# A token list made per batch, expert matrices divided during the cross stage, and first loads and stacks in halves

### What does this kernel compute?

```python
x = _layernorm(x + _L0_attn_ref(x, Wq, Wk, Wv, Wo), axis=-1)
x = _layernorm(x + _L0_xattn_ref(x, ctx_1024, xWq, xbq, xWk, xbk), axis=-1)
x = _layernorm(x + _L0_ffn_ref(x, gate_w, W, atoms, expert_atom_weights, importance, mask_idx), axis=-1)
...
        logits = jnp.clip(xt @ gate_w.T, -50.0, 50.0)
        top_w, top_idx = jax.lax.top_k(logits, TOP_K)
        rw = jax.nn.softmax(top_w, axis=-1)
        deltas = jax.nn.softmax(expert_atom_weights, axis=-1) @ atoms
        weighted = deltas * jax.nn.sigmoid(importance)
        rows = mask_idx // H
        cols = mask_idx % H
        vals = jnp.einsum('tk,tks->ts', rw, weighted[top_idx])
        xg = xt[:, cols]
        contrib = jax.ops.segment_sum((xg * vals).T, rows, num_segments=H)
        out = xt @ W.T + contrib.T
```

### Which lines change?

The matrices get places of their own beside the buffers of the cross stage (`Matrices`), and 14 of the 16 pieces are loaded and divided at chosen steps of it: high parts on ScalarE, low parts on GpSimd. The last two follow in the expert stage. The list is made batch by batch, with a fixed region of 2048 places for every expert; the last batch's marks are on VectorE, the others on GpSimd. In the expert stage the used tiles of the regions are picked out by a one-hot matmul. For room, the cross stage has one buffer instead of two for the attention's outputs and for the divided maps, and three instead of two for the rows of x. The first weights and the first inputs come in halves, the low part of the value weights is shared by GpSimd and VectorE, and the first round's stacks come in halves of four heads, with its scores in that order. Cut to its core:

```diff
+S_AT = ((167, 183), (125, 141), (48, 0), (109, 77))
+RAW_AT = (40, 44, 64, 68)
+EARLY = 3 * PIECES + 2
+class Matrices:
+    def __init__(self, nc, ctx, arena):
+        sem = lambda name: ctx.enter_context(nc.semaphore(name))
+        self.hi = [arena.at(f"s_hi{k}", [P, E, D], F32R, hi * KB) for k, (hi, lo) in enumerate(S_AT)]
+        self.lo = [arena.at(f"s_lo{k}", [P, E, D], F32R, lo * KB) for k, (hi, lo) in enumerate(S_AT)]
+        self.raw = [arena.at(f"s_raw{i}", [P, ROWS_S * E], F32, at * KB) for i, at in enumerate(RAW_AT)]
+        self.loaded = [sem(f"s_in{i}") for i in range(len(RAW_AT))]
+        self.hi_done, self.lo_done, self.lo_last = sem("s_hi_done"), sem("s_lo_done"), sem("s_lo_last")
+    def slot(self, n):
+        return n % (2 if n < PIECES else 4)
...
+    def load(self, sp, s_dram, n):
+        same = [m for m in range(n) if self.slot(m) == self.slot(n)]
+        if same:
+            sp.wait_ge(self.lo_done, same[-1] + 1)
+        sp.dma_start(self.raw[self.slot(n)][:], self.rows(s_dram, n)).then_inc(self.loaded[self.slot(n)], 16)
+    def high(self, act, n):
+        same = [m for m in range(n + 1) if self.slot(m) == self.slot(n)]
+        act.wait_ge(self.loaded[self.slot(n)], 16 * len(same))
+        act.activation(self.piece(self.hi, n), self.source(n), ACT.Copy).then_inc(self.hi_done, 1)
+    def low(self, eng, n, done):
+        eng.wait_ge(self.hi_done, n + 1)
+        eng.tensor_tensor(self.piece(self.lo, n), self.source(n), self.piece(self.hi, n).bitcast(F32), ALU.subtract).then_inc(done, 1)
...
+        if r == 0:
+            s_items = [(i, a) for half in range(2) for i in range(TILES) for a in ((half,) if i == 0 else (2 * half, 2 * half + 1))]
...
-                for src, repeat, first in ((0, 3, 0), (1, 2, 3), (2, 1, 5)):
-
-                    rows = slice(first * DK, (first + repeat) * DK)
-                    sp.dma_start(k_st[rows, r % STACKS], parts_dram[1, r, 0:repeat].rearrange("a (d h) t -> d a h t", d=DK)
-                                 ).then_inc(k_stacked[r % STACKS], 16)
-                    sp.dma_start(q_st[rows, r % STACKS], parts_dram[0, r, src].rearrange("(d h) t -> d h t", d=DK).unsqueeze(1)
-                                 .broadcast_to([DK, repeat, HR, T])).then_inc(q_stacked[r % STACKS], 16)
+                for hs in (slice(0, HR),) if r else (slice(0, HR // 2), slice(HR // 2, HR)):
+                    k_in, q_in = (first_stacked, first_stacked) if hs.stop < HR else (k_stacked[r % STACKS], q_stacked[r % STACKS])
+                    for src, repeat, first in ((0, 3, 0), (1, 2, 3), (2, 1, 5)):
+                        rows = slice(first * DK, (first + repeat) * DK)
+                        sp.dma_start(k_st[rows, r % STACKS, hs], parts_dram[1, r, 0:repeat].rearrange("a (d h) t -> d a h t", d=DK)[:, :, hs]
+                                     ).then_inc(k_in, 16)
+                        sp.dma_start(q_st[rows, r % STACKS, hs], parts_dram[0, r, src].rearrange("(d h) t -> d h t", d=DK)[:, hs].unsqueeze(1)
+                                     .broadcast_to([DK, repeat, hs.stop - hs.start, T])).then_inc(q_in, 16)
...
-            for i, w in enumerate((wq_t, wk_t, wv_t)):
+            for n, h in enumerate(HALVES):
+                sp.dma_start(w_raw[:, 0, h], wq_t.rearrange("(k p) n -> p k n", p=P)[:, h]).then_inc((first_in, w_loaded[0])[n], 16)
+                sp.dma_start(x_raw[:, h], x_t[0].rearrange("(k p) t -> p k t", p=P)[:, h]).then_inc((first_in, x_loaded)[n], 16)
+            for i, w in ((1, wk_t), (2, wv_t)):
...
+                    pool.wait_ge(w_hi_done, 3)
+                    pool.tensor_tensor(w_lo[:, 2, HALVES[1]], w_raw[:, 2, HALVES[1]], w_hi[:, 2, HALVES[1]].bitcast(F32), ALU.subtract).then_inc(const_done, 1)
...
-            for i in range(3):
+            for n, h in enumerate(HALVES):
+                act.wait_ge((first_in, w_loaded[0])[n], (32, 16)[n])
+                act.activation(w_hi[:, 0, h], w_raw[:, 0, h], ACT.Copy).then_inc((first_hi, w_hi_done)[n], 1)
+                act.wait_ge((first_in, x_loaded)[n], (32, 16)[n])
+                act.activation(x_hi[:, h], x_raw[:, h], ACT.Copy).then_inc((first_hi, x_hi_done)[n], 1)
+            for i in (1, 2):
...
+    for b in range(B - 1):
+        plan += turned("x1_t", b) + turned("o_t", b + 1)
+        plan += [("rank", b - 1)] if b else []
+        plan += rows("mix", b) + ([("list", b - 1)] if b else []) + turned("a_t", b + 1) + rows("o_proj", b + 1)
         plan += turned("x2_t", b) + [("logit", b)] + energies(b + 2)
+        plan += [("logit_t", b)] if b + 2 < B else []
+    b = B - 1
+    mix = rows("mix", b)
+    plan += turned("x1_t", b) + [("logit_t", b - 1), mix[0], ("rank", b - 1)] + mix[1:] + [("list", b - 1)]
+    plan += turned("x2_t", b) + [("logit", b), ("logit_t", b), ("rank", b), ("list", b)]
     return plan
...
+    last = B - 1
+    loads_at = {("a_t", 0, 0): (0, 1), ("x1_t", 0, 0): (2, 3), ("mix", 1, 0): (4, 5), ("o_proj", last, 0): (6, 7), ("mix", last, 0): (8, 9),
+                ("logit", last): (10, 11), ("rank", last): (12, 13)}
+    highs_at = {("o_proj", 0, 0): (0, 1), ("mix", 0, 0): (2, 3), ("o_proj", last, 0): (4, 5), ("mix", last, 0): (6, 7), ("mix", last, 2): (8, 9),
+                ("logit", last): (10, 11), ("rank", last): (12, 13)}
+    lows_at = {("o_proj", 0, 0): (0, 1), ("mix", 0, 0): (2, 3), ("o_proj", last, 0): (4, 5), ("mix", last, 0): (6,), ("x2_t", last, 0): (7, 8, 9),
+               ("logit", last): (10, 11)}
+    marks_at = {("mix", 1, 0): 0, ("mix", 2, 0): 1, ("mix", last, 2): 2}
...
+        def mark(eng, b, m):
+            for i in range(TILES):
+                eng.tensor_scalar(marks[b][0][m][:, i], g.i128[:], lane[:, b, m, i:i + 1], None, ALU.is_equal)
+                ins = eng.tensor_scalar(marks[b][1][m][:, i], g.i128[:], tile_of[:, b, m, i:i + 1], g.token[:, TILES * b + i:TILES * b + i + 1],
+                                        ALU.is_equal, ALU.mult)
+            ins.then_inc(marked, 1)
...
+                for n in loads_at.get(step, ()):
+                    if n < 2:
+                        sp.wait_ge(w_lo_done, 3)
+                    if n == 6:
+                        ob, on = bank_of[("o_t", last, KC - 1)]
+                        sp.wait_ge(full[ob], on + 1)
+                    s.load(sp, s_dram, n)
...
+                for n in lows_at.get(step, ()):
+                    if n == 2 * PIECES:
+                        pool.wait_ge(t_lo_done, KC * (turn_no[("o_t", last)] + 1))
+                        pool.wait_ge(w_lo_done, 4)
+                    s.low(pool, n, s.lo_done)
+                if step in marks_at:
+                    mb = marks_at[step]
+                    pool.wait_ge(ranked, mb + 1)
+                    if mb:
+                        lb, ln = bank_of[("list", mb - 1)]
+                        pool.wait_ge(full[lb], ln + 1)
+                    for m in range(2):
+                        mark(pool, mb, m)
...
+                for n in highs_at.get(step, ()):
+                    if n in (PIECES, 2 * PIECES):
+                        done = (("a_t", last, KC - 1), ("o_t", last, KC - 1)) if n == PIECES else (("o_proj", last, TILES - 1),)
+                        for last_read in done:
+                            lb, ln = bank_of[last_read]
+                            act.wait_ge(full[lb], ln + 1)
+                    s.high(act, n)
...
+                if kind == "rank":
+                    own = slice(TILES * b, TILES * (b + 1))
+                    dve.wait_ge(full[bank], nth + 1)
+                    link(dve.tensor_copy(tot[:], ps[bank][:, P:P + TILES * E].rearrange("p (i e) -> p e i", e=E)))
+                    link(dve.tensor_tensor_scan(run[:].rearrange("p e i -> p (e i)"), keep[:].rearrange("p e i -> p (e i)"),
+                                                tot[:].rearrange("p e i -> p (e i)"), 0.0, ALU.mult, ALU.add))
...
+                    for m in range(2):
+                        link(dve.tensor_tensor(prod[:], rank[:], g.hot[:, m, own], ALU.mult))
+                        link(dve.tensor_reduce(g.slot_f[:, m, own], prod[:], AX.X, ALU.add))
+                    link(dve.tensor_copy(g.slot_i[:, :, own], g.slot_f[:, :, own]))
...
+                    if b == last:
+                        dve.wait_ge(ranked, B)
+                        for m in range(2):
+                            mark(dve, b, m)
+                if kind == "list":
+                    if b == last:
+                        dve.tensor_tensor(g.gap[:], g.top[:, :, 1], g.top[:, :, 0], ALU.subtract)
+                    dve.wait_ge(full[bank], nth + 1)
+                    if b:
+                        dve.wait_ge(listed, b)
+                        dve.tensor_tensor(g.list_t[:], ps[bank][:, 0:P], g.list_t[:], ALU.add).then_inc(listed, 1)
+                    else:
+                        dve.tensor_copy(g.list_t[:], ps[bank][:, 0:P]).then_inc(listed, 1)
...
+                if kind == "rank":
```

(152 more changed lines are left out.)

295 lines of the change are left out of this document (132 added, 163 removed).

### Where does the old version spend its time?

One profiled execution on the slowest core, in us unless ns is written; L12 is line 12 of the kernel. 1 busy time (PEld: TensorE's weight loads), 2 busy tenths in 40 slices (PEclk: granted clock), 3 DMA queues, 4 the chain that ended last, 5 costly groups with the idle time before them and its releaser, 6 DMA issues. The chain is left out here.

```text
span 907.2 us, 14129 instructions
## 1 busy us (share of the span) xinstructions
PE 701.4 (77%) x4773; PEld 530.7 (58%) x4773; DVE 547.5 (60%) x1829; ACT 337.9 (37%) x590; POOL 188.9 (21%) x185
## 2 busy tenths in 40 slices
PE   4669999989999999998758789899502599999200
PEld 3546676667666667664447677777402488888100
DVE  5467766775656765676067789796479522222364
ACT  4115444443334443355643234232165333333022
POOL 2000210020023222332130020100022322221484
PEclk9899999999989998999988899999755699999655
DMA  6876868577766667669131050201155355554476
GB/s 226 165 141 151 207 163 215 139 178 181 168 176 140 123 138 138 115 117 271 38 116 47 1 162 1 93 1 47 55 177 161 117 162 163 163 163 128 143 242 205
DMA packets 65480, 125.58 MB, mean 138 GB/s; under 512 B 14531, under 2 KB 29635, under 8 KB 62339
## 3 DMA queue, kind: packets, MB, share of 16 engines
q1 hardware_dynamic: 52819, 105.54, 42.9%
q0 software_dynamic: 10288, 18.75, 9.0%
q10 hardware_dynamic: 2304, 0.40, 0.3%
HBM read 75.93 MB, written 48.23 MB: 137 GB/s over the span
## 5 line engine op out<-in xcount | busy, mean ns | idle before, releaser
L546 DVE CUSTOM_DVE_ANT_0 masked<-ps_s,mask 128x256 bf16<-128x256 f32 (+1 forms) x512 | 172.9, 385 | 112.7 <-PE ps_s L657 112.5
L482 ACT ACTIVATE probs<-ps_e 128x512 f32<-128x512 f32 (+1 forms) x256 | 126.2, 542 | 142.5 <-PE ps_e L683 124.0
L676 PE MATMUL ps_e<-q_st,k_st 99*128 99x256 bf16 (+1 forms) x512 | 95.5, 269 | 13.7 <-DMA q_st<-m_part 8.3
L657 PE MATMUL ps_s<-k_st,q_st 96*128 96x256 bf16 (+1 forms) x512 | 89.9, 273 | 13.3 <-DMA q_st<-parts_dram 9.6
L1356 DVE TENSOR_TENSOR l_lo<-ps_x,l_hi 128x512 fp32r<-128x512 f32 x39 | 27.0, 692 | 99.1 <-ACT l_hi L1257 99.1
L417 POOL DMA_INDIRECT s_dram<-e_value,e_index x32 | 50.2, 1568 | 129.8 <-DMA s_dram<-e_value,e_index 121.4
L676 PEld LDWEIGHTS ps_e<-q_st,k_st 99*128 99x128 bf16 x512 | 47.0, 101 | 45.7 <-ACT probs L482 13.5
L657 PEld LDWEIGHTS ps_s<-k_st,q_st 96*128 96x128 bf16 x512 | 33.9, 101 | 41.3 <-issue 16.6
L1222 POOL DMA_INDIRECT xg<-x_dram,pair_token x39 | 38.8, 995 | 90.8 <-PE ps_x L1408 76.6
L719 PE MATMUL ps_o<-probs,v_sb 128*17 128x256 f32 (+1 forms) x1024 | 56.9, 364 | 0.8 <-ACT probs L482 0.8
L1245 ACT ACTIVATE s_raw<-ps_x 128x512 f32<-128x512 f32 x39 | 23.3, 597 | 85.2 <-PE ps_x L1423 85.2
(11 more groups left out here) (229 smaller groups left out, 1452.4 us busy)
## 6 DMA issues: line engine op xcount, KB each, us to landing
parts_dram<-parts SPq DMA_DIRECT2D x32, 384.0 KB, 2.6
y_dram<-s_raw SPq DMA_DIRECT2D x39, 256.0 KB, 2.0
s_dram<-x_raw SPq DMA_DIRECT2D x16, 512.0 KB, 4.6
o_dram<-o_sb SPq DMA_DIRECT2D x32, 256.0 KB, 4.6
s_raw<-s_dram SPq DMA_DIRECT2D x16, 512.0 KB, 3.9
k_st<-parts_dram SPq DMA_DIRECT2D x16, 384.0 KB, 6.3
q_st<-parts_dram SPq DMA_DIRECT2D x16, 384.0 KB, 7.8
x_raw<-in_x_t SPq DMA_DIRECT2D x4, 1024.0 KB, 12.2
```

The source lines that it names most:

```text
L482: act.activation(probs[:, head % SLOTS, c0:c1], ps_e[e % 2][:, 0:c1 - c0], ACT.Exp).then_inc(exp_done, 1)
L546: last = dve.tensor_tensor_reduce(out=masked[:, s % 2, n * width:(n + 1) * width], in0=ps_s[s % 3][:, n * width:(n + 1) * width], in1=mask ...
L657: mm = pe.matmul(ps[:, n * width:(n + 1) * width], q_st[0:ROWS, r % STACKS, h, i * P:(i + 1) * P], k_st[0:ROWS, r % STACKS, h, (i + 1) * P ...
L676: mm = pe.matmul(ps_e[e % 2][:, c0:c0 + width], k_st[0:MROWS, r % STACKS, h, j * P:(j + 1) * P], q_st[0:MROWS, r % STACKS, h, j * P:j * P ...
```

### How long did it take before?

| | |
|---|---|
| time, median of 3 runs | 906.76 us (902.12 to 906.92) |
| profiled execution | 908.95 us, its span 907.2 us |
| granted clock of TensorE, mean | 0.889 |
| busy, share of the span | TensorE 77%, VectorE 60%, ScalarE 37%, GpSimd 21% |
| attention until about | 480 us |
| cross stage until | 655.8 us |
| expert matmuls from about 717 us to | 840 us |

### What happened to the run time?

New time over old: 1.0172, so slower.

The changed kernel took 917.93 us (median of 4 runs, 917.6 to 924.87) against 904.46 us before: a ratio of 1.0172 by the single runs, 95% interval 1.0128 to 1.0215 (the two medians alone give 1.0149). It is slower. The profiled span is 916.5 us, mean clock 0.885.

What follows compares the result with a forecast made beforehand. VectorE's dividing and token-list building were taken to hold back the first gather before the experts. 907 us, less 31 there, plus 8 in the cross stage, less 3 at the start, gave 881 us, range 866 to 896.

Steps and rivals of the forecast that it cites:

- the cross stage pays 8 us: Cross stage: list operations and ten GpSimd divisions move in beside busy TensorE and VectorE; 8 us longer expected.
- some 18 us of added small operations on VectorE: Cross stage: each earlier batch's list brings about 20 small operations (6 us) to VectorE; 8 of some 18 us show.
- Twelve divisions on GpSimd: Ten GpSimd divisions counted in the cross stage; the slower case let each of twelve there take VectorE 2.5 us.
- Behind the last logits 31 us are saved: Stretch before the experts: 61 becomes 30 us, with 23 us of list, row placing and gather left, plus 7 us.
- The 7 us added for the divisions there: Stretch before the experts: 7 us added because four GpSimd divisions there stretch VectorE's operations beside them.
- The start gains 3 us: Kernel start: stacks loaded in halves let the first scores begin before 37.64 us; 3 us saved.
- Attention, expert products and tail keep their lengths: Attention, the expert matmuls and the tail: no change in length.
- The way to the other side: Cross stage: twelve GpSimd divisions and lists' chains in TensorE's path lose 40 us, giving 913 us; chance of slower 0.05.

### Why was the prediction wrong?

The forecast was 881 us, 866 to 896, and faster; the kernel took 917.93 us, 1.3 to 2.2% slower than before. **The main cause: in and just behind the cross stage, work given to GpSimd made VectorE and TensorE stand. Its divisions of the expert matrices held VectorE's short operations (17.6 us: 900.34 us with them cut to one row in 128), and its slow marks stood in TensorE's order and ahead of the norm's factors (a further 17.6 us: 882.76 us with the lists moved behind the logits as well).** These are differences of medians, good to a few us. With both out, the kernel was 35.2 us faster than the changed one and 1.9% faster than the one before. That is what the two costs are worth, not the time of a finished kernel: it leaves out fourteen low parts. That it lies so near the 881 us is partly luck: its cross stage was 15.7 us longer than before, not 8, and the stretch behind it 36.6 us shorter, not 31.

- *The step that failed: the cross stage pays 8 us.* It paid 44.0 us (179.3 to 223.3 us). Of some 18 us of added small operations on VectorE the forecast let 8 show, without a working, and put the waits between engines that work in order at nothing. By the profiles 10.3 us of the 44.0 went with the divisions cut, a further 18.0 us with the lists placed behind the logits, and 15.7 us stayed. TensorE waited 19.6 us for marks; behind the first list, where it stood 2.79 and 4.71 us, its next transposes took 3.63 us instead of 1.91 us at a granted clock of 0.50. VectorE stood 6.29 us for factors that GpSimd made only behind its marks. The move of the lists also put VectorE's norm back behind the next map's parts; what that alone is worth was not measured.
- *Twelve divisions on GpSimd, ten of them without a price of their own.* The forecast knew the price, from a VectorE division stretched from 2.00 to 4.55 us beside one on GpSimd, but charged it only behind the last logits. It had to be asked, division by division, which VectorE operation runs beside it. The first six ran beside additions out of PSUM, TensorE's results, and statistics and cost nothing (0.69 us each, as ever); one beside the hot marks made two operations last 3.08 us instead of 0.42 us; three beside the last norm made it 9.49 us instead of 1.96 us. The last two of the twelve, and the two after them, fell behind the last logits.
- *Behind the last logits 31 us are saved.* It was 26.2 us (63.9 to 37.7 us), 5 us short. The 7 us added for the divisions there should have been about 10: the hot marks took 5.53 us and the first two operations of the expert stage 2.85 and 2.77 us, where they took 0.42, 0.22 and 0.17 us with the divisions cut, and the stretch was then 27.2 us.
- *The start gains 3 us.* Right in direction. The first scores came at 32.4 us instead of 37.6 us, and the first map transposes 8.0 us earlier in this pair of profiles. Over the seven profiles with the halves these transposes began at 466.4 to 474.2 us, 470.0 us in the mean, against 474.4 us in the one profile of before: some 4 us, less sure than one pair makes it look.
- *Attention, expert products and tail keep their lengths.* Right for the last two: 189.5 and 189.1 us from the first expert product to the end. Attention's length is part of the row above.
- *The way to the other side* (each of twelve divisions takes VectorE 2.5 us, and the lists' chains stand in TensorE's path: 40 us lost, 913 us) named both causes and nearly the sum, 44.0 us, but not its parts: six of the twelve divisions cost nothing, and the lists cost more than the divisions did in the cross stage. It had been given one chance in twenty.

The Trainium skill, page "SBUF — State Buffer", section "Who interferes with whom", says that VectorE and GpSimd share one pair of ports to SBUF; a VectorE operation in one of the faster two-port modes, or with two inputs in SBUF while GpSimd reads SBUF, contends with GpSimd for it, and the pair is an exclusive lock: whoever issues first has it for the whole instruction, while the other waits. The traces agree: the two-input hot marks went from 0.42 to 5.53 us beside two divisions, and additions with one input in PSUM stayed at 0.69 us. But a wait can outlast one instruction: with the lists behind the logits and the divisions left in, a cast of 8 elements was held 11.71 us, to the end of five divisions in a row that took 14.11 us together.

The rest, 15.7 us in the cross stage with both costs out (195.0 us), is partly visible in the trace: TensorE was busy 166.2 us instead of 156.2 us, with the ranks' and lists' matmuls 6.5 us of it, and idle 5.7 us longer. It waited 3.4 us before the ranks and 4.5 us for the logits' low parts from VectorE; before, it waited at neither. What stays open is which edit these waits come from: the ranks on VectorE, the single buffers and the marks were not tested apart.

### What carries over to other kernels?

Before work is moved onto GpSimd under another stage, look in the trace at what VectorE runs beside it, operation by operation: here one division of 2.8 us on GpSimd stopped a VectorE operation of 8 elements for its whole length, and what TensorE waits for next pays. A side task that ends in a matmul belongs at a place in TensorE's order where its input is ready, and its work on another engine behind, not ahead of, the small results that the main path needs from that engine. When one wait is taken away, read the trace again for what now meets what: here two mends of the marks let divisions meet the norm, at 7.2 us.

### What did the runs show of the hardware?

- A held VectorE operation lasted by the divisions beside it, not by its size: a scalar operation on 8 elements per partition took 2.85 us beside one GpSimd division (0.22 us without), and a cast of 8 elements 11.71 us, to the end of five in a row. In the last norm and at the start of the expert stage one VectorE operation got in between two divisions; here none did for 11.71 us.
- Not held beside the same divisions: additions out of PSUM (0.69 us), batch statistics (0.69 us), and the clipping of logits out of PSUM (0.19 us).
- GpSimd's marks of 128x128 took 0.60 and 0.80 us each, a scalar operation with one tensor input; VectorE's 0.28 and 0.34 us.
